# Retention's output products moved behind the next sequence's scores in TensorE's order

### What does this kernel compute?

```python
# x: 16 sequences of 512 x 128
x = x + layernorm(retention(layernorm(x)))      # the stage that the change touches
x = x + layernorm(ffn(layernorm(x)))            # 2 layers of local attention and a gated MLP

# retention, for each sequence
q = x @ Wq.T + bq;  k = x @ Wk.T + bk;  v = x @ Wv.T
scores = (q @ k.T) * D        # D[i, j] = 0.96875 ** (i - j) for i >= j, otherwise 0
out = scores @ v
```

### Which lines change?

In each step of retention the outputs of sequence n-3 are issued behind the scores of sequence n-2, for every n. Before, this was so from n = 15 on; for n = 3 to 14 they were issued in front of the transposes of xn. No instruction is added, removed or resized, and no other engine's order changes.

```diff
@@ def ret(n), TensorE @@
                         last = mm(ps[:, 4, i * P:(i + 1) * P], xT[:, i * P:(i + 1) * P], wz[:, 1, :], start=True, stop=True)
                     last.then_inc(rv_done, 1)
-                if n < SEQS - 1:
-                    outputs(n)
                 if 0 <= n - 1 < SEQS:
                     r = n - 1
                     pe.wait_ge(xn_ready, r + 1)
@@
                         last = mm(ps[:, score_bank(r), c], xT[:, c], z[:, c], start=True, stop=True)
                     last.then_inc(ret_s_done, 1)
-                if n >= SEQS - 1:
-                    outputs(n)
+                outputs(n)
                 if 0 <= n - 2 < SEQS:
                     r = n - 2
                     if 0 <= n - 1 < SEQS and xn_bank(n - 1) == 6:
```

### What does the profiler show before the change?

How to read it: one execution, slowest core, us unless ns; L and a number is a source line. 1 busy time by engine, 2 the same in 40 slices (tenths; PEclk the granted TensorE clock), 3 DMA queues, 4 the chain that set the end, 5 groups by cost and what they waited for, 6 DMA issues and landing times.

```text
span 1452.6 us, 44643 instructions
## 1 busy us (share of the span) xinstructions
PE 1362.1 (94%) x14991; PEld 1108.7 (76%) x15023; DVE 1094.5 (75%) x3163; ACT 1217.3 (84%) x3935; POOL 1044.2 (72%) x981
## 2 busy tenths in 40 slices
PE   7987899999999999979998999999999999988996
PEld 6975677777777777767886777777777777777885
DVE  5867788888888888865446888888888888865664
ACT  5767899999999999965665999999999999975785
POOL 5878878887887887853223888888788788853675
PEclk9999999999999999988999999999999999987998
DMA  5101111111111111110000211111111111100011
GB/s 160 42 12 38 34 33 44 37 36 38 38 36 33 43 33 40 34 43 5 0 0 19 60 36 33 38 38 40 33 43 33 37 33 43 34 19 1 22 36 58
DMA packets 48072, 51.91 MB, mean 36 GB/s; under 512 B 6189, under 2 KB 32785, under 8 KB 48017
## 3 DMA queue, kind: packets, MB, share of 16 engines
q1 hardware_dynamic: 45280, 48.65, 12.9%
q10 hardware_dynamic: 2736, 2.58, 0.6%
HBM read 9.26 MB, written 4.19 MB: 9 GB/s over the span
## 4 chain that ended last, share of the span: by engine, by line
PE 62%; ACT 22%; issue 6%; DVE 5%; POOL 3%; DMA 1%; ACTq 0%; SPq 0%; POOLq 0%; DVEq 0%
ACT prob L659 13%; PE ps L1499 9%; PE ps L1359 9%; PE ps L1396 9%; PE ps L1371 7%; PE ps L1530 5%; PE ps L1420 5%; PE ps L1469 4%; PE ps L1436 4%; ACT sq L677 3%; ACT kT L699 3%; ACT va L705 2%; PE ps L1388 2%; PE ps L1456 2%; DMA x<-in_x_dram 1%
## 5 line engine op out<-in xcount | busy, mean ns | idle before, releaser
L659 ACT ACTIVATE prob<-ps,smax 128x128 f32<-128x128 f32 x1024 | 364.9, 390 | 2.2 <-DVE smax L1084 2.2
L1090 DVE TENSOR_TENSOR sT<-ps,tab 128x512 f32<-128x512 f32 x512 | 325.9, 678 | 43.2 <-ACT sq L677 39.7
L478 POOL TENSOR_TENSOR prob<-prob,rsum 128x512 f32<-128x512 f32 x256 | 266.3, 1041 | 111.6 <-DVE rsum L1076 111.5
L463 POOL TENSOR_TENSOR qk_sum<-sT 128x1024 f32<-128x1024 f32 x128 | 302.3, 2362 | 51.7 <-DVE sT L1090 50.3
L1359 PE MATMUL ps<-wqkv_hl,hT 128*128 128x512 f32 x1152 | 330.7, 413 | 1.9 <-DVE u L1195 1.1
L471 POOL TENSOR_TENSOR qk_sum<-qk_sum,rn 128x512 f32<-128x512 f32 x256 | 261.7, 1043 | 63.9 <-DVE rn L1136 58.7
L659 ACT ACTIVATION_READ_ACCUMULATOR prob<-ps,smax 128x1 f32 x1024 | 237.1, 232 | 0.0
L1359 PEld LDWEIGHTS ps<-wqkv_hl,hT 128*128 128x128 f32 x1152 | 198.4, 190 | 30.2 <-issue 1.9
L1084 DVE TENSOR_REDUCE smax<-ps 128x4 f32<-128x512 f32 x256 | 174.8, 683 | 55.1 <-PE ps L1396 53.1
L668 ACT ACTIVATE pT<-ps 128x512 f32<-128x512 f32 x256 | 160.2, 626 | 47.9 <-PE ps L1371 47.9
L1371 PE MATMUL ps<-id_f,prob 128*128 128x128 f32 x1024 | 165.6, 285 | 2.9 <-ACT qT L697 1.9
(11 more groups left out here) (175 smaller groups left out, 2503.4 us busy)
## 6 DMA issues: line engine op xcount, KB each, us to landing
vb<-va SPq DMA_DIRECT2D x224, 128.0 KB, 2.2
xpair<-xf SPq DMA_DIRECT2D x64, 128.0 KB, 2.0
x<-in_x_dram SPq DMA_DIRECT2D x16, 256.0 KB, 2.7
out_dram<-x SPq DMA_DIRECT2D x16, 256.0 KB, 2.3
wqkv_s<-in_wqkv_dram SPq DMA_DIRECT2D x1, 768.0 KB, 4.7
wqkv_s<-in_wqkv_dram ACTq DMA_DIRECT2D x1, 768.0 KB, 4.1
w_s<-in_w_dram ACTq DMA_DIRECT2D x2, 341.0 KB
rot_s<-in_rot_dram SPq DMA_DIRECT2D x1, 512.0 KB, 6.2
```

Source lines behind the costliest of these rows:

```text
L463: nc.gpsimd.tensor_tensor(qk_sum[:, :, :], qk_c[:, :, :], qk_s[:, :, :], ALU.add).then_inc(summed, 1)
L478: nc.gpsimd.tensor_tensor(part, part, rsum[:, a * PAIRS:(a + 1) * PAIRS].unsqueeze(2).to_broadcast([P, PAIRS, P]), ALU.mult).then_inc(pn_r ...
L659: last = nc.scalar.activation(prob[:, j, :], ps[:, 3 + a, i * P:(i + 1) * P], ACT.Exp, bias=smax[:, j:j + 1], accum_out=psum_p[:, j:j + 1])
L1090: return nc.vector.tensor_tensor(dst[:, w, :].rearrange("p a (h d) -> p a h d", d=DH)[:, :, :, to:to + n], ps[:, w, :].rearrange("p a (h d ...
```

### How long did it take before?

| | |
|---|---|
| time, median of 3 runs | 1450.18 us (1449.01 to 1450.3) |
| profiled execution: its own time, its span | 1454.39 us, 1452.6 us |
| TensorE busy over the span | 1362.1 us (94%), mean granted clock 0.975 |
| TensorE from 40 to 80 us (retention) | busy for all of the 40 us, granted clock 1.00 |
| TensorE from 80 to 100 us, from 100 to 120 us | busy 17.61 and 16.29 us, granted clock 0.92 and 0.91 |
| TensorE's waits in retention's steps 3 to 14 | in step 5 alone: 1.15 us for `s_r` (L963) and 0.39 us for `u` (L485) |
| first attention product placed in step 14 | 2.33 us at 83.94 us |

### What did the forecast say?

TensorE was taken to bound retention's steady steps; twelve links of the new loop add 30 to 50 us, less about 2 and 2.3, leaving 26 to 45, taken as 36: 1486 us, between 1473 and 1498.

### Faster or slower?

Change in run time: +2.6%.

The kernel takes 1489.29 us (median of 4 runs, 1486.62 to 1490.55) against 1450.24 us before (four runs as well): slower by 39 us. The ratio, taken from the means, is 1.0259 with a 95% interval of 1.0228 to 1.0289. The profiled execution after has a span of 1487.4 us.

The account below looks back on a forecast made before the run.

Parts of the forecast that it names:

- TensorE bounds the steady steps, with VectorE's chain close behind: Retention's steady steps: TensorE never waits from 40 to 80 us, 5.31 us a step; VectorE-to-xn chain 4.72 us, 0.4 us spare.
- The output statistics lie in front of the xn of the next step: Retention: outputs of step n follow its transposes, and their statistics precede the xn that step n+1 transposes, closing a loop.
- The size of the loop: Retention: 4.72 us to xn, 1.33 transposes and scores, 1.77 outputs: 7.82 us in place of 5.31, 2.5 us more.
- The clock as a surcharge: Retention steps 3 to 14: if every gap slows TensorE, twelve links cost +50 us instead of +30 at full clock.
- The loop's cost at full clock: Retention steps 3 to 14 to their next: twelve links come to +30 us, before deductions of about 2 and 2.3 us.
- step 5's stalls: Retention step 5: the new gaps take in part of its stalls, about 2 us off the added time.
- the attention product in step 14: Retention step 14: the attention product fills a gap, 2.3 us off the added time.
- The other side: Retention: statistics do not gate xn, no gap opens, step 5's s_r wait goes; about 1449 us; within 0.2% had chance 0.03.

### Why was the prediction right?

The main cause: the move closed a loop through TensorE, VectorE, ScalarE and GpSimd, and the loop is longer than TensorE's own step (7.93 us against 5.31 us). The outputs now follow the transposes of xn, and the next xn waits for statistics of the outputs. The 39 us (1450.24 to 1489.29 us) are 12 links of this loop, each from the outputs of one step to those of the next, and the late outputs of the first of these steps. About 29 us are the loop at full clock and about 10 us TensorE at half clock behind the waits that it opens. Point by point:

- **"TensorE bounds the steady steps, with VectorE's chain close behind" held.** Before, TensorE was busy for all of 40 to 80 us, a step took 5.31 us, and xn was ready 0.4 us ahead of its transposes. With so small a reserve the move could not be free: it takes the transposes 1.56 us ahead (by the length of the outputs) and the outputs 1.33 us back (by transposes and scores), 2.9 us against a reserve of 0.4, and TensorE now waits 2.40 us for xn in most steps.
- **"The output statistics lie in front of the xn of the next step" was the decisive step, and it held.** One set of small operations makes the scales for x, x1 and the output together, so xn of sequence n waits for the outputs of sequence n-3. The same wait of VectorE also guards `s_r`, the buffer of decayed scores that the outputs read. With the output statistics taken of x in place of PSUM and a second buffer for `s_r`, so that xn waits for the outputs in neither way, the changed order took 1455.91 us; with the same cut in the old order it took 1451.15 us. With the link whole, the two orders are 39 us apart; with it cut, 4.8 us. Which of the two guards closes the loop was not tested apart; in the changed kernel the statistics come first behind the wait (they start at 68.07 us, the product that writes `s_r` at 69.63 us), and by an estimate from its rows `s_r` alone would still make a step of some 6.3 us. The Trainium skill, "TensorE: Matmul & The Clock Gate", section "Architectural detail: the array is 16× 32×32, not 1× 128×128", says that ScalarE and VectorE take their instructions strictly in order. The trace agrees: VectorE stood still for 2.96 us in front of the output statistics, with its remaining work of the step behind them.
- **The size of the loop was right.** It was forecast from rows of before as 7.82 us at full clock. It measures 7.93 us in the changed kernel's short steps and 7.94 us in every step once the wait is filled; the tenth of a us is the first matmul after a wait and the semaphores. With the outputs between transposes and scores, so that the scores are not in it, it is 7.03 us and the kernel took 1471.59 us: the cost follows the length of the loop and not the place behind the scores.
- **The clock as a surcharge was right, its share was a guess.** The range ran from a loop at full clock throughout (26 us) to one at half clock behind every wait (45 us), and 36 us was a value between them with no row behind it. That it came within 3 us of 39 is in part luck. Seven of the twelve steps ran at 9.47 to 9.66 us, five at 7.93 to 8.34. With identity products in the waits the clock stayed at 1.00 from 40 to 80 us and the kernel took 1479.62 us, 9.7 us less.
- **The loop's cost at full clock was sized 3 us too small.** The forecast had 12 links at 2.5 us, less 2 us for step 5's stalls and 2.3 us for the attention product in step 14: 26 us. It measured 29. What was left out stands in front of the first link. In step 3 the transposes already wait 0.97 us for xn, and the outputs end at 23.15 us in place of 21.15. The 12 links themselves, from there to the end of step 15's outputs, cost 25.8 us in the trace with the waits filled (95.77 us against 69.95 before). That they fit so well is luck: the forecast was 1.9 us short on both sides, after because a link is 7.94 us and some are longer, before mostly because step 15's outputs already stood behind transposes and scores, which made that link 1.3 us longer.
- **What it did not see:** some 4.8 us that the changed order costs even with the link cut (1455.91 against 1451.15 us). By the traces about 1.1 us of it is step 3's wait, 0.5 us is in step 5, and 2.5 us is a second loop of two steps through ScalarE's order, 5.63 us a step, which the first loop hides. That reading was not tested alone.
- **The other side** (statistics of the outputs gate nothing, 1449 us) is refuted by the changed kernel's trace, where xn's chain starts 0.05 us behind the end of the outputs, and by the 33 us that came back when that wait was cut.

### What carries over to other kernels?

Before moving work in the order of the engine that bounds a stage, follow each product of the moved block through the other engines to the next thing that the same engine waits for. If that lies ahead of the block in the next iteration, the move closes a loop; sum its stages from the timeline and compare with the step, since the longer one sets the time however idle each engine looks. A pooled small operation (one scale chain for three tensors) is where such links hide: it makes every user wait for the latest input. A wait can also guard more than one thing, here the statistics and the reuse of a buffer, and a cut has to free all of them.

### What did the runs show of the hardware?

Equal waits of TensorE did not have equal effects on its clock. In the changed kernel twelve gaps of 2.19 to 2.80 us stood in front of transposes in steps 4 to 16 (only step 15's was short, 0.42 us). Behind eight of them the granted clock fell to 0.50, the lower of its two levels (the outputs' first group took 1.91 us in place of 1.06, and 1.64 us in step 16), behind four it did not, and the 2.40 us gaps are found on both sides. Each fall set in from 0.2 to 1.3 us after the work had resumed, not in the gap, and was over again less than 4 us later, with TensorE working on. In the profiled execution with the outputs between transposes and scores the gaps were 1.27 to 2.17 us, one in each of eleven steps, and that group kept its 1.06 us behind all of them; so it did where identity products filled the gaps but for 0.17 us. So a gap of about 2.4 us is a risk here and one of 1.5 us was none in that execution; it was the fastest of four, and the others were not traced. The price of one fall is 1.6 us. These kernels differ in how much of each step TensorE works as well as in the length of the gap, and the runs do not tell the two apart.

The Trainium skill, "TensorE: Matmul & The Clock Gate", section "HAM oscillation — how this bites in real kernels", describes a kernel whose TensorE waits once per tile and then starts every tile throttled, and advises to restructure the loop so that it stays busy. The runs agree that waits bring the lower clock and that a busy TensorE keeps the higher one, since filling the waits gave the clock back. The count differs: here only eight of twelve such waits were followed by the lower clock.
